# ScalarE writes normalised rows column by column: the stride moves from the write to the read

## The chip, the cores and the metric

The kernel runs on one core of a Trainium2 chip. Four engines compute: TensorE (PE in the profile), VectorE (DVE), ScalarE (ACT) and GpSimd (POOL); SyncE (SP) issues the transfers. The metric is the device time of one execution in microseconds. The kernel before takes 29259.4 us, the median of 3 runs (29258.37 to 29262.74).

## The reference

Two layers work on `x` of 8 images with 64 channels of 256 x 256 pixels, float32. Each layer adds a branch to its input, and each branch starts with a group normalisation:

```python
x = x + layer0(_gn(x))      # 1x1 conv, depthwise 1/3/5 convs, channel and spatial attention, group norm
x = x + layer1(_gn(x))
# layer1, cut:
hidden = einsum('bchw,oc->bohw', x, w_hidden)            # 64 -> 304 channels
hdw = conv3x3_depthwise(hidden)                          # 304 channels
q, k, v, v_value = split(hdw, 4)                         # 76 channels each
qf, kf, vf = rfft2 of 8x8 patches of q, k, v (vf * fft_param)
out1, out2, out3 = irfft2 of amplitude and phase mixes of qf*kf and vf
cat = [v_value * layernorm(out1), v_value * layernorm(out2), v_value * layernorm(out3)]
return einsum('bchw,oc->bohw', cat, w_proj)              # -> 64 channels
```

The change lies in the `_gn(x)` at the head of layer 1, in the step that writes `(x - mean) * rstd` to the buffer from which layer 1's convolution reads.

## The kernel before, in words

One loop runs over the 8 images. For each image layer 0 is computed in several passes and its result `x1` is stored to a scratch tensor in memory (`x1d`, named x_scratch in the profile). Then layer 1 reads `x1` back.

Layer 1 of an image is 32 patch rows (`PROWS`) of 8 pixel rows each; a patch row is 4 steps (`SBROW`), so an image has 128 steps (`NSB`). In step `s` TensorE computes the hidden layer and the depthwise convolution of 4 blocks of 128 pixels (`conv`, lines 655 to 660, in the halves `conv(m, s, row, 0)` and `conv(m, s, row, 1)`), transposes the products of step s-4 (line 691), computes the Fourier transforms of the blocks (`dft`, line 676), projects step s-4 (line 702), and at the head of the next step does the inverse transforms of step s-3 (lines 627 and 628). ScalarE takes the convolution out of the PSUM banks with `evacuate` (line 845): blocks 0 and 1 after the first half, blocks 2 and 3 after the second half. The Fourier transforms wait for all four (`hdw_done`). ScalarE also takes out the transposes (line 901) and the transforms (line 908), and does squares, logarithms and exponentials for VectorE. VectorE does the products, sums and layer norms.

The input of the convolution is `ynorm`, two buffers (`k`) of two copies (`a`), each 258 columns by 8 rows per partition, with the row index innermost: element (w, r) of a copy is word 8w + r. The convolution reads 16 columns of it, 128 words in a row, as its weights operand. The patch row's input `xraw` is loaded by SyncE in picture order, [8 rows, 256 columns] with the column innermost. `normalise_rows` (lines 827 to 838) goes from one to the other: three ScalarE instructions of 2048 elements per partition each, on partitions 0 to 127 (part 0), 0 to 63 (part 1) and 64 to 127 (part 2). The third releases the convolution of that patch row and the load of the next one (`yp_done`).

The order on ScalarE is written out in `layer1`: in a step `s` with `s % 4` of 1, 2 or 3, part 0, 1 or 2 for the next patch row stands between the evacuations of the first and of the second half:

```python
if s < NSB:
    evacuate(m, s, 0)
    evacuate(m, s, 1)
if new:
    logs(m - 1, s - 1)
if s % SBROW >= 1 and s < NSB - SBROW:
    ...
    normalise_rows(row + 1, (s // SBROW + 1) % 2, s % SBROW - 1)
if s < NSB:
    evacuate(m, s, 2)
    evacuate(m, s, 3)
```

The first patch row of an image is normalised ahead of step 0, all three parts in a row, once the transfers of `x1` have landed. So an image has 3 + 31 * 3 = 96 such instructions, and the kernel 768. Steps with `s % 4 == 0` and the last four steps have none. The steps run 8 at the head, then in a loop of 8 steps a turn.

Of the kernel before, what the change touches and what calls it, by code (L numbers as in the profile page):

```python
# [21 lines left out]
C, H, W = 64, 256, 256  # L22
# [26 lines left out]
def build(nc, B, io, out):  # L49
    ctx = ExitStack()  # L50
    with ctx:
# [78 lines left out]
        def carve(parts, n):  # L130
            a = arena[0:parts, used[0]:used[0] + n]
            used[0] += n
            return a
# [4 lines left out]
        xraw = carve(128, 2 * P * W).rearrange("p (a r w) -> p a r w", a=2, w=W)  # L138
        ynorm = carve(128, 2 * 2 * (W + 2) * P).rearrange("p (k a w r) -> p k a w r", k=2, a=2, r=P)
# [584 lines left out]
        def _(act):  # L724
            fn = nc.scalar.activation
            with act.Fori(0, B) as b:
# [101 lines left out]
                def normalise_rows(row, k, part):  # L828

                    if part == 0:  # L830
                        act.wait_ge(xp_done, b * 64 * PROWS + row * 64 + 64)
                        if not isinstance(row, int) or row >= 2:
                            act.wait_ge(conv_done, b * 4 * NSB + row * 16 - 16)
                    p0, p1, a, w0 = ((0, 128, 0, 1), (0, 64, 1, 1), (64, 128, 1, 0))[part]
                    i = fn(ynorm[p0:p1, k, a, w0:w0 + W, :].rearrange("p w r -> p r w"), xraw[p0:p1, a],  # L835
                           ACT.Identity, bias=shift[p0:p1], scale=cols[p0:p1, 23:24])
                    if part == 2:
                        i.then_inc(yp_done, 1)
# [71 lines left out]
                def layer1(m, s, g):  # L910
# [12 lines left out]
                    if s == 0:  # L923
                        for part in range(3):
                            normalise_rows(0, 0, part)
# [5 lines left out]
                    if s % SBROW >= 1 and s < NSB - SBROW:  # L931
                        row = m // SBROW if isinstance(m, int) else g * 2 + (s % LBODY) // SBROW
                        normalise_rows(row + 1, (s // SBROW + 1) % 2, s % SBROW - 1)
# [516 lines left out]
```

## Time and profile before

| | |
|---|---|
| median of 3 runs | 29259.4 us |
| profiled execution: its own time | 29261.31 us |
| its span | 29259.5 us |
| PE busy | 26196.5 us, 90% |
| DVE busy | 24248.4 us, 83% |
| ACT busy | 19335.2 us, 66% |
| POOL busy | 1431.9 us, 5% |
| line 835, all forms | 768 instructions, 3196.1 us, 4164 ns each |

The busy times are shares of the whole span, and the span alternates eight times between layer 0 and layer 1. In the page's row of 40 slices PE stands at 9 tenths or more in layer 1 and at 5 to 7 tenths in the slices that touch layer 0, so what limits layer 1 is to be read from its own steps. The row of the granted clock (PEclk) stands at 9 tenths or more in layer 1.

### The profile page before, as it was taken

To read this page: it belongs to the slowest core of one execution; us is meant where nothing else is said; L and a number is where in the kernel's file an instruction comes from. 1 tells how busy PE (TensorE), PEld (TensorE's weight loads), DVE (VectorE), ACT (ScalarE), POOL (GpSimd) and SP (SyncE) were. 2 spreads that over 40 slices of the span, in tenths; PEclk is the share of its full clock that TensorE was granted. 3 is DMA by queue.
4 is the path that set the end of the run, shared out by engine and by line. 5 is a ranking of instruction groups with operands and counts; after the bars stand their busy time and mean duration, and the time that the engine had idled before them with its cause. 6 is when DMAs were issued, how large, how long until landed. Compare 5 with 4: busy or idle time off the path is not lost.

```text
span 29259.5 us, 398246 instructions
## 1 busy us (share of the span) xinstructions
PE 26196.5 (90%) x108858; PEld 15955.5 (55%) x108858; DVE 24248.4 (83%) x45752; ACT 19335.2 (66%) x32088; POOL 1431.9 (5%) x1028
## 2 busy tenths in 40 slices
PE   6699996999969999699996999979999799997999
PEld 2466644666446664466644666446664466644665
DVE  6688886888868888688886888868888688887888
ACT  4577765777657776577755777567775677756776
POOL 0100001000010001100011000110001100011000
PEclk9899998999989999899998999989999899998999
DMA  2221212212131221311113121131111321113111
GB/s 48 71 45 42 46 31 70 47 45 46 26 74 42 46 46 26 76 45 45 42 26 76 45 47 42 27 78 45 42 42 27 78 47 45 39 26 82 43 45 39
DMA packets 1187354, 1388.56 MB, mean 47 GB/s; under 512 B 52266, under 2 KB 1118870, under 8 KB 1118998
## 3 DMA queue, kind: packets, MB, share of 16 engines
q1 hardware_dynamic: 1185687, 1373.67, 20.4%
q14 instruction: 1517, 12.43, 0.1%
q8 instruction: 150, 2.46, 0.0%
HBM read 1102.53 MB, written 270.86 MB: 47 GB/s over the span
## 4 chain that ended last, share of the span: by engine, by line
issue 84%; PE 8%; DMA 2%; POOL 2%; ACT 2%; SPq 1%; DVE 0%; ACTq 0%; POOLq 0%; DVEq 0%
DMA x_scratch<-arena 2%; PE psum L655 2%; POOL arena L954 2%; PE psum L676 1%; PE psum L605 1%; PE psum L627 1%; ACT arena L835 1%; PE psum L656 1%; PE psum L702 1%; PE psum L628 1%; SPq L402 0%; PE psum L660 0%; ACT arena L802 0%; SPq L409 0%; ACT arena L901 0%
## 5 line engine op out<-in xcount | busy, mean ns | idle before, releaser
L655 PE MATMUL psum<-WA,arena 128*128 128x304 f32 x24576 | 7257.3, 432 | 667.5 <-DVE arena L1350 426.7
L655 PEld LDWEIGHTS psum<-WA,arena 128*128 128x128 f32 x24576 | 4683.6, 194 | 2664.3 <-issue 716.0
L884 ACT ACTIVATE arena<-arena 128x304 f32<-128x304 f32 x3072 | 1403.1, 457 | 2917.6 <-DVE arena L1316 2917.6
L835 ACT ACTIVATE arena<-arena,cols 64x2048 f32<-64x2048 f32 (+1 forms) x768 | 3196.1, 4164 | 136.4 <-DMA arena<-x_scratch 129.8
L1142 DVE SCALAR_TENSOR_TENSOR arena<-arena,tap_w 128x512 f32<-128x512 f32 x4096 | 3094.8, 756 | 145.5
L1234 DVE SCALAR_TENSOR_TENSOR arena<-arena 80x1216 f32<-80x1216 f32 (+1 forms) x2048 | 2165.1, 1096 | 994.5 <-ACT arena L852 985.6
L656 PE MATMUL psum<-WB,arena 128*128 128x304 f32 x8192 | 2810.4, 425 | 0.0
L845 ACT ACTIVATE arena<-psum 128x304 f32<-128x304 f32 x4096 | 1524.3, 423 | 1765.6 <-PE psum L660 1759.0
L676 PE MATMUL psum<-arena,FR 128*80 128x304 f32 x6144 | 2134.4, 429 | 219.4 <-ACT arena L845 204.3
L676 PE MATMUL psum<-arena,FI 128*80 128x304 f32 x6144 | 2152.4, 432 | 113.4 <-ACT arena L901 87.0
L627 PE MATMUL psum<-arena,GR 80*128 80x304 f32 x6144 | 2200.2, 440 | 0.0
L1281 DVE TENSOR_TENSOR arena<-psum,param 80x304 f32<-80x304 f32 x2048 | 946.4, 470 | 1435.1 <-PE psum L676 1375.6
L751 ACT ACTIVATE arena<-psum,cols 64x512 f32<-64x512 f32 (+1 forms) x3312 | 2075.1, 649 | 32.3
L628 PE MATMUL psum<-arena,GI 80*128 80x304 f32 x6144 | 2094.4, 423 | 0.0
L908 ACT ACTIVATE arena<-psum 80x304 f32<-80x304 f32 x4096 | 1714.2, 418 | 303.9 <-PE psum L676 59.7
L852 ACT ACTIVATE arena<-arena,cols 80x1216 f32<-80x1216 f32 x1024 | 1341.1, 1310 | 864.8 <-issue 833.5
L656 PEld LDWEIGHTS psum<-WB,arena 128*128 128x128 f32 x8192 | 1585.7, 194 | 560.9 <-issue 34.8
L954 POOL TENSOR_TENSOR arena<-arena 128x512 f32<-128x512 f32 x512 | 651.9, 1273 | 23319.1 <-ACT arena L771 23319.1
L702 PE MATMUL psum<-arena,WP 128*64 128x256 f32 (+1 forms) x12288 | 1737.4, 401 | 22.4 <-ACT arena L901 22.4
L548 PE MATMUL psum<-arena,K 128*128 128x512 f32 x3840 | 1710.8, 591 | 0.0
L691 PE MATMUL psum<-consts,arena 128*128 128x128 f32 (+1 forms) x12288 | 1607.3, 282 | 108.8 <-DVE arena L1339 108.8
L901 ACT ACTIVATE arena<-psum 128x512 f32<-128x512 f32 (+1 forms) x3072 | 1587.4, 592 | 111.6 <-PE psum L691 111.6
(163 smaller groups left out, 43587.8 us busy)
## 6 DMA issues: line engine op xcount, KB each, us to landing
arena<-x_scratch SPq DMA_DIRECT2D x1024, 512.0 KB, 7.6
arena<-in_x SPq DMA_DIRECT2D x800, 512.0 KB, 6.2
x_scratch<-arena SPq DMA_DIRECT2D x256, 512.0 KB, 6.8
arena<-x_scratch SPq DMA_DIRECT2D x512, 256.0 KB, 3.9
out<-arena SPq DMA_DIRECT2D x512, 256.0 KB, 3.4
arena<-band_scratch SPq DMA_DIRECT2D x8, 1344.0 KB, 5.7
band_scratch<-arena SPq DMA_DIRECT2D x1, 1344.0 KB, 4.9
x_scratch<-padrow SPq DMA_DIRECT2D x16, 64.0 KB, 2.0
```

The lines of the kernel that those rows point to most:

```text
L548: mm(o, K5[:, 1, dx, :], near[:, above:above + 2, dx:dx + W], start=False, stop=False)
L627: mm(o, GR[:, :], z[:, 0, :], start=True, stop=False)
L628: mm(o, GI[:, :], z[:, 1, :], start=False, stop=True).then_inc(idft_done, 1)
L655: mm(o, pixels(q, slice(0, 128), 0, dx), WA[:, dx, :], start=(dx == 0), stop=False)
L656: mm(o, pixels(q, slice(0, 128), 1, 0), WB[:, 0, :], start=False, stop=False)
L676: mm(psum[0:NF2, dft_bank[k], 0:SBN], (FR, FI)[k % 2][:, :], hdw[:, t % 4, :, (k // 2) * E:(k // 2) * E + E], start=True, stop=True).then_ ...
L702: last = mm(psum[64 * h:64 * h + 64, proj_bank, 0:256], WP[0:rows, k, :], catT[0:rows, k, 256 * h:256 * h + 256], start=(k == 0), stop=(k ...
L751: i = fn(ring[64 * to:64 * to + 64, slot:slot + n, 2:2 + W], c1[half, r0_:r0_ + n, :], ACT.Silu, bias=b1[half])
L835: i = fn(ynorm[p0:p1, k, a, w0:w0 + W, :].rearrange("p w r -> p r w"), xraw[p0:p1, a], ACT.Identity, bias=shift[p0:p1], scale=cols[p0:p1, ...
L908: fn(spec[:, t % 2, c, :], psum[0:NF2, dft_bank[c], 0:SBN], ACT.Copy).then_inc(ft_done, 1)
L1142: i = v.scalar_tensor_tensor(o, rows, tap_w[:, k:k + 1], o, ALU.mult, ALU.add)
L1234: v.scalar_tensor_tensor(z, over[:, k0:k1, :].rearrange(flat), THR, z, ALU.subtract, ALU.min).then_inc(done, 1)
```

## The change

One line of `normalise_rows` is written the other way round. The instructions are the same in number, place, function, operands and waits; only the order in which each walks through its 2048 elements is another.

```diff
                     p0, p1, a, w0 = ((0, 128, 0, 1), (0, 64, 1, 1), (64, 128, 1, 0))[part]
-                    i = fn(ynorm[p0:p1, k, a, w0:w0 + W, :].rearrange("p w r -> p r w"), xraw[p0:p1, a],
+                    i = fn(ynorm[p0:p1, k, a, w0:w0 + W, :], xraw[p0:p1, a].rearrange("p r w -> p w r"),
                            ACT.Identity, bias=shift[p0:p1], scale=cols[p0:p1, 23:24])
```

Before, the read goes through `xraw` word by word (a row of 256 columns after the other) and each write lands 8 words (32 bytes) behind the one before it. After, the write goes through `ynorm` word by word, and the read takes the 8 rows of a column: 7 steps of 256 words (1024 bytes) on, then back to the next column.

## Rows read from the trace of the kernel before

**Rows 1.** Groups by line and form on ACT: busy us, mean ns, idle before.

```profile
L835 ACT ACTIVATE arena<-arena,cols 64x2048 f32<-64x2048 f32 x512 | 2132.3, 4165 | 6.7
...
L835 ACT ACTIVATE arena<-arena,cols 128x2048 f32<-128x2048 f32 x256 | 1065.4, 4162 | 129.8 <-DMA arena<-x_scratch 129.8
```

**Rows 2.** Windows, one step each: length, busy (count) by engine, PEclk, DMA.

```profile
2439.88:2459.18 19.30, 19.30 (x90) 12.39 (x89) 18.07 (x36) 11.78 (x24) 0.00 (x0) 1.00 0.30 73
2459.18:2479.03 19.85, 19.65 (x90) 12.34 (x88) 17.98 (x36) 15.50 (x25) 0.00 (x0) 1.00 0.00 0
2479.03:2498.87 19.84, 19.65 (x90) 12.35 (x89) 18.07 (x36) 15.61 (x25) 0.00 (x0) 1.00 0.09 21
2419.69:2439.88 20.19, 19.65 (x89) 12.34 (x88) 17.98 (x36) 15.77 (x25) 0.00 (x0) 1.00 0.39 86
```

**Rows 3.** Timeline of a step without line 835: start us, us, engine, line.

```profile
2449.07 0.78 PE L660 MATMUL psum<-WB,arena 64*128 64x304 f32 x4
...
2449.88 0.74 ACT L845 ACTIVATE arena<-psum 128x304 f32<-128x304 f32 x2 [3.28 <-PE psum L660]
...
2451.15 0.68 PE L676 MATMUL psum<-arena,FR 128*80 128x304 f32 x2
```

**Rows 4.** Timeline of a step with part 0.

```profile
2465.80 4.18 ACT L835 ACTIVATE arena<-arena,cols 128x2048 f32<-128x2048 f32 x1
...
2468.37 0.78 PE L660 MATMUL psum<-WB,arena 64*128 64x304 f32 x4
...
2469.76 0.77 ACT L845 ACTIVATE arena<-psum 128x304 f32<-128x304 f32 x2
...
2470.66 0.73 PE L676 MATMUL psum<-arena,FR 128*80 128x304 f32 x2
```

**Rows 5.** Timeline of a step with part 2.

```profile
2426.44 4.16 ACT L835 ACTIVATE arena<-arena,cols 64x2048 f32<-64x2048 f32 x1
...
2428.88 0.78 PE L660 MATMUL psum<-WB,arena 64*128 64x304 f32 x4
...
2430.62 0.74 ACT L845 ACTIVATE arena<-psum 128x304 f32<-128x304 f32 x2
```

**Rows 6.** Timeline of ACT where its loop turns.

```profile
2521.58 1.31 ACT L852 ACTIVATE arena<-arena,cols 80x1216 f32<-80x1216 f32 x1 [7.79 <-issue]
```

**Rows 7.** Timeline ahead of layer 1's first step, first image.

```profile
1206.26 11.91 ACT L835 ACTIVATE arena<-arena,cols 128x2048 f32<-128x2048 f32 x3 [16.89 <-DMA arena<-x_scratch]
1218.31 3.38 PE L655 MATMUL psum<-WA,arena 128*128 128x304 f32 x6 [30.67 <-ACT arena L835]
```

**Rows 8.** Timeline of steps 1 and 3 of the first image; window with clock.

```profile
1243.73 0.78 PE L660 MATMUL psum<-WB,arena 64*128 64x304 f32 x4
1245.86 0.75 ACT L845 ACTIVATE arena<-psum 128x304 f32<-128x304 f32 x2
1246.73 1.29 PE L676 MATMUL psum<-arena,FR 128*80 128x304 f32 x2 [2.22 <-ACT arena L845]
...
1283.58 0.80 PE L676 MATMUL psum<-arena,FR 128*80 128x304 f32 x2 [2.20 <-ACT arena L845]
...
1246.73:1250.43 3.70, 3.70 (x8) 1.99 (x9) 0.00 (x0) 1.18 (x3) 0.00 (x0) 0.56 0.00 0
```

**Rows 9.** Groups on ACT that read and write word by word with a bias column.

```profile
L852 ACT ACTIVATE arena<-arena,cols 80x1216 f32<-80x1216 f32 x1024 | 1341.1, 1310 | 864.8 <-issue 833.5
...
L855 ACT ACTIVATE arena<-arena,cols 80x608 f32<-80x608 f32 x1024 | 807.5, 789 | 134.5 <-DVE arena L1281 134.2
```

**Rows 10.** Groups on DVE that read PSUM: 8 words apart, word by word.

```profile
L1350 DVE TENSOR_TENSOR arena<-arena,psum 128x256 f32<-128x256 f32 x1024 | 419.5, 410 | 83.3 <-PE psum L702 83.3
...
L1281 DVE TENSOR_TENSOR arena<-psum,param 80x304 f32<-80x304 f32 x2048 | 946.4, 470 | 1435.1 <-PE psum L676 1375.6
```

**Rows 11.** The group with the longest time per element, on POOL.

```profile
L954 POOL TENSOR_TENSOR arena<-arena 128x512 f32<-128x512 f32 x512 | 651.9, 1273 | 23319.1 <-ACT arena L771 23319.1
```

## The prediction

> **What bounds the kernel now.** I read the page first, and in it the costliest groups: line 835 is the costliest group of ScalarE, but ScalarE is busy for only 66% of the span, so its busy time alone says nothing. The groups kept apart by form come next [rows 1]: whether on 64 or 128 partitions, an instruction of line 835 takes 4.16 us for 2048 elements. Then I cut layer 1 into windows of one step each, from one first matmul of line 655 to the next [rows 2]. Here the reader is to see that the step without line 835 takes 19.30 us, with TensorE busy for all of it at a granted clock of 1.00, while the steps with part 0, 1 and 2 take 19.85, 19.84 and 20.19 us. VectorE has the same 18.0 us of work in all four, so TensorE is the floor at 19.30 us, and line 835 costs 0.55, 0.54 and 0.89 us a step above it.
>
> The timeline tells how. In the step without line 835 ScalarE sat idle when the second half of the convolution came out, and started the evacuation (line 845) 0.81 us after the first matmul of line 660; the transforms (line 676) began 2.08 us after that matmul [rows 3]. With part 0 the same distances are 1.39 and 2.29 us, since line 845 starts only when line 835 is through [rows 4]: it is 0.58 us late. With part 2 it is 1.74 us, 0.93 us late [rows 5]. So what a step with line 835 loses is the lateness of ScalarE's next instruction, on which TensorE's transforms wait; a little is lost on the way, the rest arrives. Two other places hang on it. Ahead of step 0 of each image TensorE waits for three of these instructions in a row, 11.91 us [rows 7]. In steps 1 to 3 of an image there is no transpose of an older step to fill the gap: line 845 starts 2.13 us after line 660 in step 1, 1.32 us late, TensorE idles 2.22 us (2.20 in step 3, the last of the three), and in the first image its clock falls to 0.56 for the transforms behind, 3.70 us for eight matmuls [rows 8].
>
> **The change part by part.** Nothing is removed, added or moved: 768 instructions keep place, waits and operands, and no transfer changes. Each one trades a write that steps 8 words for a read that steps 256 words. So there is one unknown, the new duration of line 835, and a curve that says what the kernel makes of it.
>
> The duration first. No row shows ScalarE reading SBUF with a step. From below: if the read were free, line 835 would cost what line 852 and 855 cost, which also carry a bias column: 1310 ns for 1216 elements, 789 ns for 608 [rows 9], so 0.857 ns an element and 268 ns fixed, 2.02 us for 2048. The step of the write thus now costs (4165 - 268) / 2048 = 1.90 ns an element, 2.2 times the plain price. From above, same kind: if the read's step costs what the write's step costs, 4.16 us again, and no change. Worse than that: the longest time per element of any large group is GpSimd's, 1273 ns for 512 elements [rows 11], 2.49 ns, which would make 5.1 us. The only row with a stepped source is VectorE's line 1350: it reads PSUM 8 words apart and takes 410 ns for 256 elements, 1.60 ns each, against 470 ns for 304, 1.55 ns, where line 1281 reads it word by word [rows 10]: no visible price, but another engine and another memory. Of the two near rows one says 2.02 us (a read, elsewhere) and one 4.16 us (this engine and memory, a write). I take the middle, 3.09 us, a gain of 1.07 us an instruction. The choice matters little, as the curve shows.
>
> The Trainium skill (Vector Engine (DVE) Microarchitecture Reference, section Measured stream behaviour on trn2) lists for VectorE 1.054 ns an element with contiguous streams and 1.73 ns when one source hops 4 KiB at every element. If ScalarE lost in the same ratio, an estimate from that page, line 835 would take 268 + 2048 x 0.857 x 1.64 = 3.15 us, and the sum below would come to 28719 us; no run here shows it yet.
>
> The curve, in four terms. (1) Patch rows 1 to 30 of an image, steps 4 to 123: each has one instruction of each part. Any saving above 0.93 us takes all the lateness away, since line 845 then waits for TensorE and no longer for line 835, and the step falls to 19.30 us: 0.55 + 0.54 + 0.89 = 1.98 us a patch row, x 30 x 8 = 475 us. More saving than that lies idle on ScalarE. Below 0.58 us the saving counts nearly in full, in all three. (2) Ahead of step 0: 3 x 1.07 x 8 = 26 us, in full, as TensorE only waits there. (3) Steps 1 to 3: 3 x 1.07 x 8 = 26 us, since the lateness there, 1.32 us, is larger than the saving. (4) The clock behind those gaps: the eight matmuls took 3.70 us at a clock of 0.56, so about 3.70 x 0.56 = 2.1 us at 1.00, and the fall costs 1.6 us a time; it falls in some of these 24 steps, and with a gap of 1.15 us instead of 2.2 it should mostly stay up. Between 0 and 24 x 1.6 = 38 us; I take 19. Sum 546 us.
>
> Not touched: the step in which ScalarE's loop turns, where ScalarE itself sat 7.79 us in "issue" [rows 6]; an earlier ScalarE turns earlier. The write's new order cannot delay the convolution, which waits for the whole part 2.
>
> The sum is made against the profiled execution, 29261.3 us, 1.9 us above the median: 29261 - 546 = 28715 us.
>
> **Rivals.** (a) Partial: the read's step costs nearly as much, line 835 between 3.23 and 4.09 us. At 3.68 us (0.48 saved) terms 1 to 3 give 30 x 8 x 1.4 + 12 + 12 = 360 us, 28900 us; over the whole case 28750 to 29200. For it speaks that the stepped write costs 2.2 times the plain price in the same memory.
>
> (b) No change: the step costs the same on either side, line 835 stays near 4.16 us, and the time is 29261 us. For it: same engine, same memory, and both walks leave the neighbourhood of a word at every element. Against it: the only stepped read in the trace is free [rows 10]. The Trainium skill (SBUF — State Buffer, section Specifications (TRN2)) speaks for this one: full bandwidth needs at least two hits on a 16-byte line, and every access that goes to a new line pays, which 32 bytes and 1024 bytes both do. Under this head falls also that line 835 gets shorter but something else holds the steps at 19.85 us; then only term 2 is left, 29235 us. The step without line 835 speaks against that: it does the same work of VectorE and TensorE in 19.30 us [rows 2].
>
> (c) Slower: a read 1024 bytes on costs more than a write 32 bytes on. From 4.16 us upward every 0.1 us is paid at once, since ScalarE is already late in every such step: 768 x 0.1 = 77 us. It decides as soon as the instruction takes over 4.24 us. At GpSimd's price, 5.1 us, that is 768 x 0.94 = 720 us, 29980 us. For it speaks that the step is 32 times as long as the write's; against it, that nothing in the trace steps a read and is slow.
>
> **How the numbers follow.** Chances: line 835 under 3.23 us 0.58 (28660 to 28750, this case's own range); partial (a) 0.17; no change (b) 0.12; slower (c) 0.13. The low end is the price of a free read, 2.14 us saved: 475 + 51 + 8 x 3 x 1.32 + 38 = 596 us, 28665. The upper end takes in (a) and (b) and leaves (c) out: 29270. About 0.2%, 58 us, is what a measurement of this kernel can tell from no change; that is 0.08 us of line 835. Faster 0.75, same 0.12, slower 0.13.
>
> **What the profile after would show.** Line 835 at about 3.1 us, between 2.0 and 3.2, in all forms. Windows of steps with part 0, 1 and 2 at 19.30 us, like the one without. Line 845 of the second half starting 0.8 us after line 660 and naming line 660 as what it waited for in all four steps of a patch row. Ahead of step 0 the three instructions in about 9 us instead of 11.91. The waits of line 676 for line 845 down to steps 1 to 3 of an image, shorter by 1 us there. The prediction is wrong if line 835 stays over 3.3 us, or if it falls and the steps do not, which would mean that ScalarE's lateness was not what TensorE waited for.

## The result and the profile after

After the change the kernel takes 29182.0 us, the median of ten runs, against 29261.1 us before (ten runs): a ratio of 0.9973, 95% interval 0.9963 to 0.9983. One of the ten runs after took 33892 us at a granted clock of 0.76, where the others had 0.95, and the ratio leaves it out. The profiled execution took 29172.8 us, 88 us less than the one before. So the change is worth 0.27%, where 1.9% was forecast.

The groups by line and form of the kernel after, as in [rows 1]:

```profile
L835 ACT ACTIVATE arena<-arena,cols 64x2048 f32<-64x2048 f32 x512 | 2060.0, 4024 | 6.7
...
L835 ACT ACTIVATE arena<-arena,cols 128x2048 f32<-128x2048 f32 x256 | 1028.3, 4017 | 126.7 <-DMA arena<-x_scratch 126.7
```

Line 835 went from 4.16 to 4.02 us: the stepped read costs nearly what the stepped write did. Windows of one step each, as in [rows 2], without line 835 and with parts 0, 1 and 2:

```profile
2432.90:2452.20 19.30, 19.30 (x90) 12.39 (x88) 18.07 (x36) 11.78 (x24) 0.00 (x0) 1.00 0.30 72
2452.20:2471.96 19.76, 19.60 (x90) 12.35 (x89) 17.98 (x36) 15.42 (x25) 0.00 (x0) 1.00 0.00 0
2471.96:2491.72 19.76, 19.61 (x89) 12.35 (x88) 18.06 (x36) 15.54 (x25) 0.00 (x0) 1.00 0.09 23
2412.84:2432.90 20.06, 19.65 (x89) 12.35 (x88) 17.97 (x35) 15.65 (x25) 0.00 (x0) 1.00 0.40 88
```

The floor of 19.30 us is the same, and the steps with parts 0, 1 and 2 came down by 0.09, 0.08 and 0.13 us only. The timeline of the step with part 0, as in [rows 4]:

```profile
2458.82 4.01 ACT L835 ACTIVATE arena<-arena,cols 128x2048 f32<-128x2048 f32 x1
...
2461.39 0.78 PE L660 MATMUL psum<-WB,arena 64*128 64x304 f32 x4
...
2462.73 0.72 ACT L845 ACTIVATE arena<-psum 128x304 f32<-128x304 f32 x2
...
2463.58 0.73 PE L676 MATMUL psum<-arena,FR 128*80 128x304 f32 x2
```

Line 845 still waits behind line 835: it starts 1.34 us after line 660, where 0.81 is on time and 1.39 was measured before. Ahead of step 0 the three instructions take 11.37 us instead of the 11.91 of [rows 7]:

```profile
1204.25 11.37 ACT L835 ACTIVATE arena<-arena,cols 128x2048 f32<-128x2048 f32 x3 [15.78 <-DMA arena<-x_scratch]
```

In step 1 of the first image TensorE still idles 2.10 us (2.22 in [rows 8]) and its transforms still start at the lower clock: the first pair takes 1.30 us and the next 1.22, where 0.73 and 0.68 is the length at a granted clock of 1.00 (see e2). Over the 3.70 us from 1243.94 on the granted clock was 0.56, as before.

```profile
1243.94 1.30 PE L676 MATMUL psum<-arena,FR 128*80 128x304 f32 x2 [2.10 <-ACT arena L845]
...
1245.03 1.22 PE L676 MATMUL psum<-arena,FI 128*80 128x304 f32 x2
```

The first table gives the mean length of a step in the first image's loop, from one first matmul of line 702 to the next, for the two kernels and four of the experiments below (13 of the two kinds that go with a turn of ScalarE's loop, 14 or 15 of the others).

| us | before | after | e3 both stepped | e5 pitch 264 | e2 word by word | e4 split |
|---|---|---|---|---|---|---|
| part 0 | 19.83 | 19.76 | 19.96 | 19.90 | 19.29 | 19.29 |
| part 0, first after the turn | 20.38 | 20.35 | 20.47 | 20.29 | 19.30 | 19.30 |
| part 1 | 19.83 | 19.75 | 19.95 | 19.88 | 19.29 | 19.30 |
| part 2 | 20.19 | 20.05 | 20.25 | 20.18 | 19.29 | 19.30 |
| no part | 19.30 | 19.30 | 19.30 | 19.30 | 19.29 | 19.30 |
| no part, with the turn | 25.53 | 25.47 | 25.57 | 25.87 | 25.32 | 25.55 |

The second table adds up all 8 images of the profiled executions, stage by stage, as a difference to before.

| us against before | after | e3 | e5 | e2 | e4 |
|---|---|---|---|---|---|
| ahead of step 0, from line 835 to TensorE's start | -4.3 | +3.1 | +1.0 | -45.9 | -4.3 |
| steps 0 to 4 | -8.0 | +11.4 | +4.6 | -56.1 | -60.3 |
| steps 5 to 127 | -71.6 | +63.8 | +50.4 | -550.1 | -543.6 |
| layer 0, and behind step 127 | -4.6 | -4.9 | +27.7 | -22.3 | -11.2 |
| all | -88.5 | +73.4 | +83.7 | -674.4 | -619.4 |

Of the change's gain, 84 us lie where line 835 runs. Of the 8.0 us in steps 0 to 4, about 3 us are shorter gaps (0.13 us in each of the 24 steps 1 to 3 of the 8 images). The other 5 go with the clock: the twelve matmuls of line 676 in such a step take about 4.98 us when they start at 1.2 GHz (mean granted clock 0.66) and 3.29 at 2.4 GHz, and they started at 1.2 GHz in 15 of the 24 steps after, in 18 before. The count is 23 in e3 and 20 in e5, so three fewer may be chance. In layer 0 and behind step 127 no line 835 runs, so differences of that row's size, up to 28 us, are not to be put down to it.

### The profile page after: what moved, and what is told of

The parts are those of the page before. It is cut to its first block, busy times and chain, and to the rows that moved or that the text cites. A ratio compares the mean times of both kernels' runs of the same rounds, so it can differ in the third digit from the quotient of the medians.

```text
span 29171.0 us, 398246 instructions
## 1 busy us (share of the span) xinstructions
PE 26177.5 (90%) x108858; PEld 15969.6 (55%) x108858; DVE 24247.2 (83%) x45752; ACT 19258.8 (66%) x32088; POOL 1431.9 (5%) x1028
## 4 chain that ended last, share of the span: by engine, by line
issue 84%; PE 8%; DMA 3%; POOL 2%; ACT 2%; SPq 1%; DVE 0%; ACTq 0%; POOLq 0%; DVEq 0%
DMA x_scratch<-arena 2%; PE psum L655 2%; POOL arena L954 2%; PE psum L676 1%; PE psum L605 1%; PE psum L627 1%; ACT arena L835 1%; PE psum L656 1%; PE psum L702 1%; PE psum L628 1%; SPq L402 0%; PE psum L660 0%; ACT arena L802 0%; SPq L409 0%; PE psum L691 0%
## 5 line engine op out<-in xcount | busy, mean ns | idle before, releaser
L835 ACT ACTIVATE arena<-arena,cols 64x2048 f32<-64x2048 f32 (+1 forms) x768 | 3087.5, 4021 | 133.4 <-DMA arena<-x_scratch 126.7
```

Source lines behind the costliest of these rows:

```text
L835: i = fn(ynorm[p0:p1, k, a, w0:w0 + W, :], xraw[p0:p1, a].rearrange("p r w -> p w r"), ACT.Identity, bias=shift[p0:p1], scale=cols[p0:p1, ...
```

## The experiments

Theory A: a step of more than a few bytes costs ScalarE about 1.8 to 1.9 ns an element on either side, and the kernel answers to line 835 as the prediction's curve says. Rivals: the 4.02 us are not the read's own price (B, E); the steps hang on something other than ScalarE's lateness (C); in e4, the moved half makes something else late (D).

**e1: the price alone.** A kernel of its own, with instructions of this form for every pair of walks, each on its own line:

```python
for _ in range(6): t(fn(shaped(dst, 256, 8), hop(src, 256), ACT.Identity, bias=b, scale=s))
```

| line | engine | write | read |
|---|---|---|---|
| 95 | ScalarE | word by word | word by word |
| 96, 97, 98 | ScalarE | word by word | step of 2, 4, 8 words |
| 100 to 103 | ScalarE | word by word | 8 rows column by column, pitch 256, 260, 264, 1024 words |
| 105, 106 | ScalarE | word by word | the same in pairs of words, from an even, an odd word |
| 111 | ScalarE | 8 runs of 256 elements 8 words apart (before's) | word by word |
| 115 | ScalarE | 8 rows column by column | 8 rows column by column, pitch 256 |
| 116 | ScalarE | runs 8 words apart | runs 8 words apart |
| 64, 65, 66 | VectorE | as 95, as 100, as 111 | as 95, as 100, as 111 |

> Leaves the whole computation out: 22 forms of a ScalarE instruction of 2048 elements on 128 partitions with bias and scale columns (lines 95 to 116), six each, one after the other with nothing else running; then four forms on VectorE (64 to 67) and three on GpSimd (80 to 82). Only 512 KB of the output is written. Theory A (a step costs ScalarE about 1.8 to 1.9 ns an element on either side, whatever its length): word by word (95) 2.0 us; reads with a step of 8 or 9 words (98, 99, 104) and reads of a column of 8 rows at a pitch of 256, 260, 264 or 1024 words (100 to 103) all near 4.0 us; writes with a step of 8 words (110, 111) near 4.2 us. Theory B (the 4.02 us after the change come from the pitch of 1024 bytes or from other engines at work in the kernel): line 100 at 3.2 us or less here, or lines 101 and 102 well below line 100. Runs of two words (105, 113): 2.0 us if a pair is enough for the full rate, 4.0 if not. Both sides stepped (114 to 116): near 4.2 us if the larger one counts, near 6 us if they add.

Groups by line of e1 (busy us, mean ns):

```profile
L98 ACT ACTIVATE arena<-arena,cols 128x2048 f32<-128x2048 f32 x6 | 24.4, 4063 | 0.2
...
L111 ACT ACTIVATE arena<-arena,cols 128x2048 f32<-128x2048 f32 x6 | 24.3, 4047 | 0.2
L116 ACT ACTIVATE arena<-arena,cols 128x2048 f32<-128x2048 f32 x6 | 24.3, 4044 | 0.2
...
L102 ACT ACTIVATE arena<-arena,cols 128x2048 f32<-128x2048 f32 x6 | 24.3, 4044 | 0.2
...
L97 ACT ACTIVATE arena<-arena,cols 128x2048 f32<-128x2048 f32 x6 | 24.1, 4011 | 0.2
L101 ACT ACTIVATE arena<-arena,cols 128x2048 f32<-128x2048 f32 x6 | 23.9, 3980 | 0.2
...
L115 ACT ACTIVATE arena<-arena,cols 128x2048 f32<-128x2048 f32 x6 | 23.0, 3827 | 0.2
L100 ACT ACTIVATE arena<-arena,cols 128x2048 f32<-128x2048 f32 x6 | 22.9, 3824 | 0.2
L103 ACT ACTIVATE arena<-arena,cols 128x2048 f32<-128x2048 f32 x6 | 22.9, 3824 | 0.2
...
L106 ACT ACTIVATE arena<-arena,cols 128x2048 f32<-128x2048 f32 x6 | 18.0, 3004 | 0.2
L65 DVE TENSOR_SCALAR arena<-arena,cols 128x2048 f32<-128x2048 f32 x6 | 14.7, 2452 | 0.2
L96 ACT ACTIVATE arena<-arena,cols 128x2048 f32<-128x2048 f32 x6 | 13.4, 2227 | 0.2
...
L105 ACT ACTIVATE arena<-arena,cols 128x2048 f32<-128x2048 f32 x6 | 13.0, 2160 | 0.2
...
L66 DVE TENSOR_SCALAR arena<-arena,cols 128x2048 f32<-128x2048 f32 x6 | 12.8, 2127 | 0.2
...
L95 ACT ACTIVATE arena<-arena,cols 128x2048 f32<-128x2048 f32 x6 | 12.6, 2093 | 46.0 <-DVE cols L55 45.8
...
L64 DVE TENSOR_SCALAR arena<-arena,cols 128x2048 f32<-128x2048 f32 x6 | 8.1, 1347 | 458.0 <-ACT arena L116 457.9
```

Word by word 2.09 us, before's write 4.05, after's read 3.82 with nothing else running. So 3.82 of the 4.02 us are the instruction's own, and B falls as the main cause; the other 0.20 us come only in the kernel. A step of 4 words already costs all of it (4.01), a step of 2 words or runs of two words almost nothing (2.23 and 2.16; 3.00 when the pairs start on an odd word). Both sides stepped cost no more than one (lines 115 and 116). The pitch matters a little: 3.82 at 256 words, 3.98 at 260, 4.04 at 264.

**e2: line 835 without a step.**

```diff
-fn(ynorm[p0:p1, k, a, w0:w0 + W, :], xraw[p0:p1, a].rearrange("p r w -> p w r"),
+fn(ynorm[p0:p1, k, a, w0:w0 + W, :],
+   xraw[p0:p1, a].rearrange("p (r h) w -> p (r h w)", h=1).rearrange("p (w r) -> p w r", r=P),
```

> Line 835 reads and writes word by word, so the normalised pixels land in the wrong places; everything else is as after the change. Theory A with the lateness curve of the prediction: line 835 falls to 2.0 us (2.14 saved), the steps with parts 0, 1 and 2 fall to 19.30 us, line 845 of the second half waits for line 660 in every step, and the time is 28665 to 28690 us. Rival C (what the steps lose hangs on something other than ScalarE's lateness): line 835 falls to 2.0 us, the steps stay at 19.7 us or above, only the part ahead of step 0 is saved, and the time is about 29100 us.

28594.0 us, ratio 0.9771 (0.9754 to 0.9787) to before. The group of line 835, a window of a step with part 1, and its timeline:

```profile
L835 ACT ACTIVATE arena<-arena,cols 64x2048 f32<-64x2048 f32 x512 | 1068.3, 2086 | 6.7
```

```profile
2430.74:2450.04 19.30, 19.30 (x89) 12.39 (x88) 18.07 (x36) 13.77 (x25) 0.00 (x0) 1.00 0.10 24
```

```profile
2437.36 2.09 ACT L835 ACTIVATE arena<-arena,cols 64x2048 f32<-64x2048 f32 x1
2440.75 0.74 ACT L845 ACTIVATE arena<-psum 128x304 f32<-128x304 f32 x2 [1.30 <-PE psum L660]
...
1238.78 0.73 PE L676 MATMUL psum<-arena,FR 128*80 128x304 f32 x2 [0.90 <-ACT arena L845]
1239.36 0.68 PE L676 MATMUL psum<-arena,FI 128*80 128x304 f32 x2
```

The steps with a part are at 19.30 us, line 845 now names line 660 as what it waited for, and in step 1 (the last two rows) TensorE idles 0.90 us and its clock stays up. C falls. The 668 us are even more than the 571 to 596 expected. By the second table steps 5 to 127 lose 550 us, where the curve had 475: about 58 of the 75 us more come from the first part 0 after a turn, which had cost 20.38 us and not 19.84, and 23 from the steps with the turn itself. The head gives 46 us, and steps 0 to 4 give 56: in steps 1 to 3 the 24 gaps shrink from 51.9 us in total to 21.6, and the transforms start at 2.4 GHz in all 24 steps, where 18 had started at 1.2 (18 x 1.69 = 30 us), about 60 us by these figures, near the 56. The last 22 of the profiled execution's 674 us lie where line 835 does not run.

**e3: both sides stepped.**

```diff
-fn(ynorm[p0:p1, k, a, w0:w0 + W, :], xraw[p0:p1, a].rearrange("p r w -> p w r"),
+fn(ynorm[p0:p1, k, a, w0:w0 + W, :].rearrange("p (n t) r -> p t r n", t=8),
+   xraw[p0:p1, a].rearrange("p r (n t) -> p t r n", t=8),
```

> Line 835 walks so that both sides step: the read 8 words, the write 64 words; the result is that of the kernel. If the larger of two prices counts: line 835 at 4.1 to 4.3 us and the time within 60 us of before, 29261. If the prices add: about 6 us; every 0.1 us above 4.16 costs 77 us by the curve, so about 30700 us.

```profile
L835 ACT ACTIVATE arena<-arena,cols 64x2048 f32<-64x2048 f32 x512 | 2164.6, 4228 | 6.7
```

4.23 us, so the larger price counts and the two don't add. The time of the one run was 29334.8 us, 73 us above before, a little outside the 60 expected. The curve upward gives 768 x 0.065 = 50 us. The steps with part 2 did grow by 0.06 us, those with parts 0 and 1 by 0.12; the reason is in e5.

**e4: the work in two places.** After's walk, each part in two halves of 128 columns:

```diff
...
                     if old:
                         copy_vv(m - 3, s - 3)
+                    if s % SBROW >= 1 and s < NSB - SBROW:
...
+                        normalise_rows(row + 1, (s // SBROW + 1) % 2, s % SBROW - 1, 0, 2)
+                    if old:
                         deviation_squares(m - 3, s - 3)
...
-                        normalise_rows(row + 1, (s // SBROW + 1) % 2, s % SBROW - 1)
+                        normalise_rows(row + 1, (s // SBROW + 1) % 2, s % SBROW - 1, 1, 2)
```

> After's walk, but each part in two halves of 128 columns: the first ahead of the squares of line 884 (where ScalarE waits about 2 us for VectorE), the second at the old place. The three instructions ahead of step 0 stay whole. Lateness curve: a half takes about 2.1 us, the second half ends before line 660 does, steps fall to 19.30 us, and the time is 28700 to 28770 us though ScalarE does as much as before or a little more. Rival C: steps stay near 19.76 us and the time near 29180. Rival D: the first half makes the squares late, VectorE waits for them, and part of the gain is lost: 28800 to 29000 us.

28633.9 us, ratio 0.9783 (0.9767 to 0.98): 66 us below the range expected, which rested on the same curve as e2's and was too small for the same reasons. The place in the kernel after into which the first half goes (ScalarE waits 2.07 us for VectorE ahead of line 884), then the timeline of a step with part 0 in e4, and its window:

```profile
2451.69 0.44 ACT L877 ACTIVATE arena<-arena 128x304 f32<-128x304 f32 x1
2454.20 0.46 ACT L884 ACTIVATE arena<-arena 128x304 f32<-128x304 f32 x1 [2.07 <-DVE arena L1316]
```

```profile
2417.93 0.44 ACT L877 ACTIVATE arena<-arena 128x304 f32<-128x304 f32 x1
2418.28 2.18 ACT L835 ACTIVATE arena<-arena,cols 128x1024 f32<-128x1024 f32 x1
2420.44 0.46 ACT L884 ACTIVATE arena<-arena 128x304 f32<-128x304 f32 x1
...
2425.06 2.21 ACT L835 ACTIVATE arena<-arena,cols 128x1024 f32<-128x1024 f32 x1
...
2428.45 0.74 ACT L845 ACTIVATE arena<-psum 128x304 f32<-128x304 f32 x2 [1.18 <-PE psum L660]
```

```profile
2418.44:2437.74 19.30, 19.30 (x90) 12.39 (x88) 17.98 (x36) 16.01 (x27) 0.00 (x0) 1.00 0.00 0
```

ScalarE spends more on line 835 than before (2.2 us twice a step), and the steps are at the floor. The first half fits into the time in which ScalarE waited for VectorE before the squares: line 884 starts 2.51 us after line 877, with the half between them as without it. D falls: the squares are not late here, and all steps with halves are at 19.30 us.

**e5: another pitch.** The rows of `xraw` lie 264 words apart.

```diff
-xraw = carve(128, 2 * P * W).rearrange("p (a r w) -> p a r w", a=2, w=W)
+xraw = carve(128, 2 * P * (W + 8)).rearrange("p (a r w) -> p a r w", a=2, w=W + 8)[:, :, :, 0:W]
```

> After's walk, but the rows of the input buffer lie 264 words apart instead of 256, so the read steps 264 words. Alone on the chip a column read took 3.82 us at a pitch of 256 words and 4.04 us at 264; the write of before 4.05 us. Theory A (line 835 is faster after the change only because a step of 256 words happens to be a little cheaper than one of 8): line 835 rises from 4.02 to about 4.24 us, and the time to 29320 to 29350 us, the change's gain gone and slightly more, as with both sides stepped (4.23 us, 29335). Rival E (a stepped read is cheaper than a stepped write whatever the pitch): line 835 stays at 4.02 us and the time near 29180 us.

29337.5 us, ratio 1.0025 (1.0015 to 1.0035) to before. Line 835 rose, so E falls. But it came to 4.16 us, not 4.24, the duration that it had before, and yet the kernel is 75 us slower than before. The timeline shows a part of why:

```profile
2463.85 4.19 ACT L835 ACTIVATE arena<-arena,cols 128x2048 f32<-128x2048 f32 x1
2467.93 0.73 ACT L845 ACTIVATE arena<-psum 128x304 f32<-128x304 f32 x2
```

Here line 845 starts 4.08 us after line 835; before it started 3.96 us after one just as long [rows 4]. Behind the stepped write the next instruction began 0.22 us before the end, behind the stepped read it begins 0.11 us before. The first of the two instructions of line 845 is in turn shorter behind the stepped read, 0.41 us against 0.47 (medians of the 240 parts 0), so about half of the difference arrives: the steps with part 1, and with part 0 away from the turn, are 0.05 to 0.07 us longer, 20 us in all 8 images. Of the rest of the profiled execution's 84 us, 34 fall on the steps with the loop's turn (25.87 against 25.53, single ones between 24 and 27 us), 28 on layer 0 and on what lies behind step 127. Neither is settled: the wider rows also move every buffer behind `xraw` by 512 bytes, and no run parts that from the pitch. Without these two parts the time would have missed theory A's range, since line 835 came out 0.08 us shorter than expected: that it fell inside is luck.

**e6: the split with before's walk.** In the two halves, the write is stepped and the read goes word by word.

> Before's walk (stepped write) in the two halves of the split kernel. If the change works only through ScalarE's lateness and through the head of each image: once the lateness is covered the walk is worth 0.54 us a head, 8 x 0.54 = 4 us; steps with halves at 19.30 us, and 28625 to 28650 us against the 28634 us of the split with after's walk. Rival: the walk costs TensorE or VectorE something by itself; then the steps exceed 19.30 us and the time exceeds 28680 us.

28633.1 us, ratio 0.9783 (0.9767 to 0.9799): the same as e4 within 1 us, with the steps with halves at 19.30 us. Once the lateness is covered the walk makes no difference that these runs can tell.

**e7: the head shared as well.** e4, and ahead of step 0 ScalarE does part 0 while VectorE does parts 1 and 2:

```diff
...
-                        for part in range(3):
-                            normalise_rows(0, 0, part)
+                        normalise_rows(0, 0, 0)
...
+                dve.wait_ge(xp_done, b * 64 * PROWS + 64)
+                for p0, p1, w0, c0, c1 in ((0, 64, 1, 0, W), (64, 128, 0, 0, 192), (64, 128, 0, 192, W)):
+                    if c0:
+                        dve.wait_ge(head_done, b + 1)
+                    last = v.tensor_scalar(ynorm[p0:p1, 0, 1, w0 + c0:w0 + c1, :].rearrange("p w r -> p r w"),
+                                           xraw[p0:p1, 1, :, c0:c1], cols[p0:p1, 23:24], shift[p0:p1], ALU.mult, ALU.add)
+                last.then_inc(yp_done, 1)
```

(`head_done` counts part 0 on ScalarE.)

> The split kernel, and ahead of step 0 of each image part 0 on ScalarE beside parts 1 and 2 on VectorE (written with before's walk; alone on the chip VectorE took 2.13 us for that). The head falls from 11.4 to about 4.5 us, and TensorE's wait there by as much: 8 x 6.9 = 55 us, 28580 us. If something else ends last at the head (a transfer, the clock of TensorE after a shorter wait), less than 30 us is gained: over 28600 us.

28583.1 us, ratio 0.9766 (0.975 to 0.9782) to before, 51 us below e4, as expected. The head (the line numbers are shifted by one to six here):

```profile
1203.88 3.88 DVE L1236 TENSOR_SCALAR arena<-arena,cols 64x2048 f32<-64x2048 f32 x2 [16.55 <-DMA arena<-x_scratch]
1207.93 0.75 DVE L1236 TENSOR_SCALAR arena<-arena,cols 64x512 f32<-64x512 f32 x1 [0.17 <-ACT arena L836]
1208.83 3.38 PE L656 MATMUL psum<-WA,arena 128*128 128x304 f32 x6 [23.07 <-DVE arena L1236]
```

From the first instruction to TensorE's start it is 4.95 us instead of e4's 11.5. This and e2 are the fastest kernels of the study.

## Why the prediction was wrong

**The step that failed** is "The duration first": line 835 was taken at 3.09 us, a saving of 1.07 us, and it came to 4.02 us, a saving of 0.14. I had set two rows beside each other as equally near and took the middle. They were not: the row on the same engine and memory (the stepped write, 4.16 us) gave the price within 4%, while VectorE's stepped read of PSUM [rows 10] says nothing of ScalarE and SBUF. Measured alone, the read costs 3.82 us against the write's 4.05 and 2.09 without a step. "The choice matters little, as the curve shows" hid this: the curve is flat only where the saving is above 0.93 us, and 0.14 lies far below. The case that came about is rival (a), with line 835 and the time both near its slow end (4.09 us, 29200 us); it had 0.17. What (b) gave as its reason, the same engine and memory, was the nearer description.

The Trainium skill (SBUF — State Buffer, section Specifications (TRN2)) had rival (b)'s rule, that full bandwidth needs two hits on a 16-byte line, and e1 agrees: with a step of 2 words, two hits, 2.23 us; with 4 words, one hit, 4.01 us, and hardly more beyond. The ratio from VectorE's table in the Trainium skill (Vector Engine (DVE) Microarchitecture Reference, section Measured stream behaviour on trn2), 1.64 for a source that hops, does not carry over to this instruction. Measured in e1, the change's read takes 3824 / 2093 = 1.83 times as long as the plain instruction on ScalarE, and on VectorE, too, it is 2452 / 1347 = 1.82.

**The curve** had the right mechanism. TensorE waits for line 845 behind line 835, and a short line 835 takes the steps to 19.30 us: e2 and e4 show it from two sides, one by a shorter instruction, one by the same work elsewhere. Term 1 was too small, 475 for 550 us in e2, since the first part 0 after each turn cost more than the one that I had read, and since the steps with the turn, called not touched, came down by 23 us; why they did is open. Terms 3 and 4 are borne out by e2, where the gaps of steps 1 to 3 shrink to 0.90 us and the clock stays up: about 30 us each, against 32 and at most 38 in the prediction's sum for a free read.

"Below 0.58 us the saving counts nearly in full, in all three" held for part 2 (0.14 of 0.14 us) and not for parts 0 and 1 (0.08 of 0.14): there the next instruction had overlapped the stepped write's end by 0.22 us, and overlaps the stepped read's by 0.10, so that it starts only 0.03 us earlier; its first instruction is also shorter behind the read (0.41 us against 0.47), which gives the rest. Hence 72 us in steps 5 to 127, and not 720 x 0.14 = 101.

**The rivals.** That something else holds the steps is refuted by e2; that a longer read step costs more, (c), by e1: a pitch of 1024 words costs 3.82 us like one of 256, less than the write's 4.05.

## What to carry to other kernels

The transposing copy on ScalarE paid for its step once, on whichever side it was, so turning it round was worth 3% of that instruction at a pitch of 256 words and nothing at 264; look for the cover instead. Ask of a long instruction what stands right behind it on its engine and who waits for that: here two halves, one of them in a gap of the same engine, gave eight times the change's gain without making anything faster. For an operation that the trace does not show, the row on the same engine and memory was the near one here, though its direction differed.

## What the runs showed of the hardware that was not expected

Stepped on both sides, a ScalarE instruction cost no more than on one (3.83 and 4.04 us alone on the chip). A stepped instruction is slower while the other engines work: part 0 with the stepped write took 4.05 us ahead of step 0 and 4.17 in the steps, with the stepped read 3.82 and 4.03; word by word there was no difference (2.09 both times). Which of the engines or transfers does it, no run shows. What follows a stepped instruction overlaps it differently: by 0.22 us behind the write and 0.10 behind the read for parts 0 and 1, and not at all for part 2, on partitions 64 to 127, where line 845 started 0.02 us after the end in either kernel. VectorE takes less time for the same walks, 2.45 us for the read and 2.13 us for the write that cost ScalarE 3.82 and 4.05, but word by word it also takes less, 1.35 us against 2.09. GpSimd took 3.79 us for the read and 2.05 us word by word (e1), so its row [rows 11], an instruction with two inputs, was no guide to a single-input copy.
